# An attention and experts kernel: the first batch's position table loaded in one piece per block, between the key copies

## The chip, the cores and the metric

The kernel runs on one core of one Trainium2 chip. The metric is the time of one execution on the device, in microseconds (us). Less is better.

## The reference

The reference takes x (4 batches of 256 tokens, 128 features) and a context of the same shape. It adds causal attention with 16 heads of 8 features and a relative position term, and then a mixture of eight experts of which each token uses two:

```
q = layernorm(x) Wq + bq;  k = ctx Wk + bk;  v = ctx Wv + bv
attn = softmax(causal((q k^T + skew(q Er^T)) / sqrt(8)))
x = x + attn v
g = softmax(layernorm(x) gate), the two largest kept and divided by their sum
x = x + sum over e of g[e] * (relu(layernorm(x) W1[e] + b1[e]) W2[e] + b2[e])
```

`skew(q Er^T)` is the position term: the score of row i against column j takes row 255 - i + j of the table Er.

## The kernel before

**Attention in blocks.** The work of attention is cut into 32 blocks, `ORDER[n] = (b, k)`: four batches b, in each of them eight blocks k of 32 query rows. Block k looks at `32 * (k + 1)` keys. A block's 32 rows are four groups of 8 rows. For each group and each half of the heads one matmul of `scores(n)` (L855) gives the key term and the position term together: its left operand `q_mix` holds the queries twice, once laid out for the keys and once, in the other 64 partitions, for the table. Its right operand is the tile `windows`. In each of its two halves 64 partitions hold the keys and the other 64 hold the table of positions, shifted for the rows of that group. `window(k, g)` is the column at which block k's group g begins; block k takes `4 * 32 * (k + 1)` columns, so 128 columns for k = 0 and 1024 for k = 7.

**What fills `windows`.** Two kinds of transfer write it, both from SyncE's queue:

- `er_load(k0, k1)` (L584, L585) loads the table's columns of the blocks k0 up to k1 from HBM, one transfer for each half (64 partitions of float32). The table stays for all four batches, so it is loaded once. Which blocks go together is said by `ER_CHUNKS` (L193): blocks 0, 1 and 2 alone, then 3 and 4 together, then 5, 6 and 7 together. Each chunk has a semaphore of its own, named by its first block.
- `spread_keys(b, k)` (L589) copies batch b's keys from the tile `kT` to block k's columns, one transfer for each half, repeated for the four groups. This happens for each batch anew. Block 0 of the first batch is spread by ScalarE instead (L1214).

A piece of block k is 32(k + 1) KB in one half, for the table and for the keys alike: 64 KB for k = 1, 192 KB for k = 5, 256 KB for k = 7.

**The order on SyncE (L600 to L611).** It is written out by hand: x, the weights, the table for blocks 0, 1 and 2, the rest of x; then a wait for the first batch's keys (`k0_copied`); then the key copies for blocks 1 to 7 with the two larger loads of the table among them. After these come the key copies of the next batches (L613 to L617): the copies of (b + 1, k) wait until `scores` of (b, k) are done, since they write the same columns. Small loads (gate, route, b2) and the clearing of a scratch tensor (L628, 2 MB) stand among these.

**The order on TensorE (L1063 to L1081).** For each block: `scores(n)`, then `turn(n - 1)`, the transposes of the block before (L885), then one step of the preparation of the next batch (L786 to L817), and at some blocks `values` (L905). Before the first matmul, `scores(n)` waits (L844 to L849) for the table of its block (only in the first batch and only where a chunk begins with this block), for the keys spread for its block (`spread[k]`), and for the exponentials of block n - 2, which used the same bank. VectorE takes the row maxima (L1325, L1329) and copies the transposes (L1343), ScalarE takes the exponentials (L1166) and copies the rows of `q_mix` for the next batch (L1131, L1134), and GpSimd makes `q_expand` (L677).

The attention of all blocks is followed by the experts: rows gathered by GpSimd (L726), matmuls with the gathered rows (L971, L985), and the experts of the last two batches (L1025, L1040).

Of the kernel before, what the change touches and what calls it, by code (L numbers as in the profile page):

```python
# [42 lines left out]
PER_BATCH = S // BLOCK  # L43
# [55 lines left out]
def window(k, g):  # L99

    return GROUPS * BLOCK * k * (k + 1) // 2 + g * BLOCK * (k + 1)
# [88 lines left out]
VW = 32  # L190

WARM = (6, 2, 0, 2, 2, 0, 4, 4)
ER_CHUNKS = ((0, 1), (1, 2), (2, 3), (3, 5), (5, PER_BATCH))  # L193


PREP_AT = [[] for n in range(BLOCKS)]
# [18 lines left out]
def done_count(b, step):  # L215

    if b == 0:
        return FIRST_STEPS.index(step) + 1
    return len(FIRST_STEPS) + len(STEPS) * (b - 1) + STEPS.index(step) + 1


def copied_count(b, step):

    return done_count(b, step) - len(ROWS_STEPS) * b
# [17 lines left out]
def build(nc, t):  # L242
    ctx = ExitStack()
    with ctx:
# [6 lines left out]
        def sem(name):  # L251
            return ctx.enter_context(nc.semaphore(name))
# [125 lines left out]
        def weights(i):  # L378

            if i < IN_MIX:  # L380
                return mix_home[:, PACK * i:PACK * (i + 1)]
            i -= IN_MIX
            if i < IN_EXPAND:
                return expand_home[:, PACK * i:PACK * (i + 1)]
            half, at = divmod(i - IN_EXPAND, PER_HALF)
            return windows[:, half, PACK * at:PACK * (at + 1)]
# [10 lines left out]
        def store_operands(p):  # L397

            w = len(pair_tiles(p))
            return (t["ys"][2 * P * p:2 * P * p + P * w, :].rearrange("(s p) d -> p s d", p=P),  # L400
                    slots_home(2 * p, w).rearrange("p (s d) -> p s d", d=D))
# [56 lines left out]
        def head_operands(b, h):  # L458

            rows = slice(DH * h, DH * (h + 1))  # L460
            return (q_mix[rows, b % 2, h // HALF, :, :, h % HALF, :].rearrange("p s g r -> p (s g) r"),
                    qT[rows, :, :].rearrange("p s (g r) -> p (s g) r", r=ROWS))
# [8 lines left out]
        def spread_operands(b, k, half):  # L471

            keys = BLOCK * (k + 1)
            rows = slice(HP * half, HP * (half + 1))
            out = windows[rows, half, window(k, 0):window(k + 1, 0)].rearrange("p (g n) -> p g n", g=GROUPS)
            return out, kT[rows, b, 0:keys].unsqueeze(1).to_broadcast([HP, GROUPS, keys])
# [4 lines left out]
        const_loaded = sem("const_loaded")  # L481
        er_loaded = {k0: sem(f"er_loaded_{k0}") for k0, _ in ER_CHUNKS}
        mask_loaded = sem("mask_loaded")
# [90 lines left out]
        @block.sync  # L574
        def _(sp):
            x_in = t["x"].rearrange("b (s p) d -> p (b s) d", p=P)
            out = t["out"].rearrange("b (s p) d -> p (b s) d", p=P)
            sp.dma_start(x_sb[:, 0:2, :], x_in[:, 0:2, :]).then_inc(x_loaded, 16)
            sp.dma_start(wqkv[:, :], t["wqkv"]).then_inc(wqkv_loaded, 16)

            def er_load(k0, k1):

                c0, c1 = window(k0, 0), window(k1, 0)
                sp.dma_start(windows[HP:P, 0, c0:c1], t["er"][:, c0:c1]).then_inc(er_loaded[k0], 16)  # L584
                sp.dma_start(windows[0:HP, 1, c0:c1], t["er"][:, c0:c1]).then_inc(er_loaded[k0], 16)  # L585

            def spread_keys(b, k):
                for half in range(2):
                    sp.dma_start(*spread_operands(b, k, half)).then_inc(spread[k], 16)  # L589

            def diagonal(b):

                sp.wait_ge(prep_copied, copied_count(b, Q_T))
                for h in range(POOL_HEADS, H):
                    sp.dma_start(*head_operands(b, h)).then_inc(diagonal_loaded, 16)

            def store(b):
                sp.dma_start(out[:, 2 * b:2 * b + 2, :], x1[:, 2 * b:2 * b + 2, :]).then_inc(stored, 16)

            for k0, k1 in ER_CHUNKS[:3]:  # L600
                er_load(k0, k1)
            sp.dma_start(x_sb[:, 2:TILES, :], x_in[:, 2:TILES, :]).then_inc(rest_loaded, 16)
            sp.wait_ge(k0_copied, 1)
            spread_keys(0, 1)
            spread_keys(0, 2)
            er_load(*ER_CHUNKS[3])
            spread_keys(0, 3)
            spread_keys(0, 4)
            er_load(*ER_CHUNKS[4])
            for k in range(5, PER_BATCH):  # L610
                spread_keys(0, k)  # L611
            for n in range(BLOCKS - PER_BATCH):
                b, k = ORDER[n + PER_BATCH]  # L613
                sp.wait_ge(scores_done, n + 1)
                if n % PER_BATCH == 0:
                    sp.wait_ge(prep_copied, copied_count(b, K_LN_T))
                spread_keys(b, k)  # L617
                if b > 1 and k == DIAGONAL_AT:
                    diagonal(b)
                if n == 1:  # L620
                    sp.dma_start(gate_sb[:, :], t["gate"]).then_inc(gate_loaded, 16)
                if n == 3:
                    sp.dma_start(route[:, :], t["const_route"]).then_inc(route_loaded, 16)
                if n == 5:
                    sp.dma_start(b2_sb[:, :], t["b2"]).then_inc(b2_loaded, 16)
                if n == 8:
                    nothing = zeros[:, 0:512].bitcast(F32).unsqueeze(1).to_broadcast([P, E * TOKENS * D // P // 256, 256])
                    sp.dma_start(t["xs"].rearrange("(p r) d -> p (r d)", p=P).rearrange("p (r c) -> p r c", c=256),  # L628
                                 nothing).then_inc(slots_cleared, 16)

            sp.wait_ge(lane_ready, 1)
            sp.wait_ge(prep_done, done_count(B - 1, ROWS_3))
            sp.wait_ge(scores_done, (B - 1) * PER_BATCH)
            sp.wait_ge(rows_scattered, 16 * 2 * TOP * ROUTED)
            for i in range(SLOT_TILES):
                if i == IN_MIX + IN_EXPAND:
                    sp.wait_ge(scores_done, BLOCKS - 3)
                lane = sp.value_load(lane_at[0:1, i:i + 1], min_val=0, max_val=E - 1)
                sp.dma_start(weights(i), t["packed"][bass.ds(lane, 1), :, :].rearrange("e p f -> (e p) f")
                             ).then_inc(weights_loaded[i // 2], 16)  # L640
            for e0 in range(0, E, E // PACKED_PARTS):
                e1 = e0 + E // PACKED_PARTS
                sp.dma_start(packed[:, e0:e1, :], t["packed"][e0:e1].rearrange("e p f -> p e f")
                             ).then_inc(packed_loaded, 16)
            for p in range(PAIRS):
                sp.wait_ge(slot_out_copied, p + 1)
                sp.dma_start(*store_operands(p)).then_inc(slots_stored, 16)
            sp.wait_ge(added, E)
            store(ROUTED)
            for b in range(ROUTED):  # L650
                sp.wait_ge(combined, 2 * b + 2)
                store(b)
            sp.wait_ge(added, 2 * E)
            store(B - 1)
            sp.wait_ge(stored, 16 * B)
# [463 lines left out]
        def _(act):  # L1119
# [17 lines left out]
            def act_out(n):  # L1137

                for c, _, _ in units_of(n):
                    if by_act(n, c):  # L1140
                        u = TILE_OF[n]
                        act.wait_ge(turned, UNITS_BEFORE[n] + c + 1)
                        if u >= 2 and n == FIRST_BLOCK[u]:
                            act.wait_ge(pv_done, u - 1)
                        if n == FIRST_BLOCK[1]:
                            act.wait_ge(probs_zeroed, 2)
                        (out, src), = turned_operands(n, c)
                        act.activation(out, src, ACT.Copy).then_inc(act_copied, 1)  # L1148
# [526 lines left out]
```

## Time and profile before

| what | value |
|---|---|
| time, median of 3 runs | 175.15 us (172.84 to 176.12) |
| time of the profiled execution | 173.77 us |
| its span, first to last instruction | 171.6 us |
| TensorE busy | 154.7 us, 90% |
| VectorE busy | 118.1 us, 69% |
| ScalarE busy | 97.6 us, 57% |
| GpSimd busy | 74.9 us, 44% |
| mean granted TensorE clock | 0.999 of 2.4 GHz |

All positions in time below are microseconds from the start of the span. The profiled execution's time is its span and 2.2 us around it. A time that stands in a row as `x us to landing` is counted from the issue of the transfer on its queue until its semaphore was raised. In a profile, a letter q behind an engine (SPq) means its queue's sequencer, which issues transfers.

### The profile page before, as it was taken

What the parts mean: (1) busy time and instruction counts of PE and PEld (TensorE: products, weight loads), DVE (VectorE), ACT (ScalarE), POOL (GpSimd) and SP (SyncE); (2) the same over time, 40 slices, a digit from 0 to 9 for tenths busy, and PEclk for the clock granted to TensorE, in tenths of its full rate; (3) what the DMA queues carried; (4) which work ended last, traced back from release to release, by engine and by line L of the source; (5) the groups of instructions that cost most, each with busy time, mean ns of one, the idle gap of its engine ahead of it and who ended that gap; (6) DMA issues with size and microseconds to landing.
All of it is one profiled execution on the core that took longest, in us unless ns stands there. A gap on an engine that the chain in (4) does not pass through costs nothing.

```text
span 171.6 us, 4790 instructions
## 1 busy us (share of the span) xinstructions
PE 154.7 (90%) x1754; PEld 129.0 (75%) x1755; DVE 118.1 (69%) x392; ACT 97.6 (57%) x266; POOL 74.9 (44%) x80
## 2 busy tenths in 40 slices
PE   6887797999999999998988797888899999999993
PEld 3456576778887788886877685577799999889992
DVE  2398974486978597977699888947289436635722
ACT  2384686894596793596783645474435435335350
POOL 8139599820355500547844406777510007720000
PEclk9999999999999999999999999999999999999999
DMA  5869999998893699412896158899932211211101
GB/s 147 251 149 245 219 191 225 190 237 186 256 306 34 50 240 201 89 12 17 145 246 164 46 141 240 276 303 277 373 104 61 61 52 31 61 31 34 51 12 31
DMA packets 34887, 25.68 MB, mean 150 GB/s; under 512 B 13648, under 2 KB 31040, under 8 KB 34736
## 3 DMA queue, kind: packets, MB, share of 16 engines
q1 hardware_dynamic: 32896, 22.49, 53.3%
q0 software_dynamic: 1376, 2.14, 6.1%
q10 hardware_dynamic: 592, 0.74, 1.3%
q8 instruction: 14, 0.23, 0.6%
q14 instruction: 9, 0.07, 0.1%
HBM read 11.59 MB, written 4.13 MB: 92 GB/s over the span
## 4 chain that ended last, share of the span: by engine, by line
PE 54%; DVE 21%; DMA 7%; POOL 7%; issue 6%; ACT 2%; SPq 0%; DVEq 0%; POOLq 0%
PE sc L855 11%; PE sc L1040 8%; PE sc L1025 8%; PE pt L885 7%; DVE probsT L1343 5%; POOL ctxT L726 4%; DMA kT<-slot_in,row_at 4%; PE pt L985 3%; PE prep_ps L817 3%; DMA wqkv<-in_wqkv 2%; PE sc L971 2%; DVE neg_max L1329 2%; PE tile_ps L905 2%; ACT probs L1166 1%; DVE q_sb L1295 1%
## 5 line engine op out<-in xcount | busy, mean ns | idle before, releaser
L1166 ACT ACTIVATE probs<-sc,neg_max 128x32 f32<-128x32 f32 (+7 forms) x128 | 39.4, 378 | 29.5 <-DVE neg_max L1329 15.9
L855 PE MATMUL sc<-windows,q_mix 128*64 128x128 f32 (+7 forms) x512 | 41.1, 299 | 1.9 <-issue 1.2
L855 PEld LDWEIGHTS sc<-windows,q_mix 128*64 128x64 f32 x512 | 26.6, 137 | 9.9 <-issue 5.2
L1343 DVE COPY probsT<-pt 128x512 f32<-128x512 f32 (+3 forms) x48 | 24.4, 508 | 8.0 <-PE pt L885 7.3
L885 PE MATMUL pt<-wide,probs 128*128 128x128 f32 (+3 forms) x172 | 25.7, 282 | 3.6 <-ACT probs L1166 3.6
L677 POOL TENSOR_TENSOR q_expand<-q_sb,wide 128x512 f32<-128x512 f32 x14 | 15.4, 1120 | 27.9 <-DVE v_one L1288 22.2
L885 PEld LDWEIGHTS pt<-wide,probs 128*128 128x128 f32 (+3 forms) x172 | 17.8, 131 | 9.2 <-ACT probs L1166 5.3
L1203 ACT ACTIVATE hT<-sc,packed 128x256 f32<-128x256 f32 x32 | 13.4, 470 | 16.8 <-PE sc L1025 16.8
L1542 DVE SCALAR_TENSOR_TENSOR x<-sc,gates,x 128x128 f32<-128x128 f32 x32 | 9.7, 346 | 14.1 <-PE sc L1040 14.1
L1040 PEld LDWEIGHTS sc<-packed,hT 128*128 128x128 f32 x128 | 16.7, 191 | 1.0 <-ACT hT L1203 0.2
L1329 DVE TENSOR_REDUCE neg_max<-sc 128x4 f32<-128x128 f32 (+7 forms) x32 | 16.1, 502 | 1.7 <-PE sc L864 1.3
L1040 PE MATMUL sc<-packed,hT 128*128 128x128 f32 x128 | 17.0, 275 | 0.0
L1025 PE MATMUL sc<-xn2T,packed 128*128 128x256 f32 x64 | 16.7, 384 | 0.0
L1325 DVE TENSOR_REDUCE neg_max<-sc 128x2 f32<-128x256 f32 (+4 forms) x20 | 11.1, 553 | 5.8 <-PE sc L864 5.7
L757 POOL DMA_INDIRECT ctxT<-slot_out,result_at x8 | 7.7, 963 | 15.4 <-DMA slot_out<-xT 13.2
L864 PE MATMUL sc<-mask_bf 128*64 128x64 bf16 x128 | 12.8, 193 | 0.0
L905 PE MATMUL tile_ps<-probsT,v_one 128*32 128x128 f32 x384 | 12.1, 275 | 0.4 <-DVE attn L1351 0.4
L685 POOL TENSOR_TENSOR q_mix<-qT,wide 64x1024 f32<-64x1024 f32 x6 | 12.3, 2047 | 0.5
L1025 PEld LDWEIGHTS sc<-xn2T,packed 128*128 128x128 f32 x64 | 10.9, 191 | 1.1
L1148 ACT ACTIVATE probsT<-pt 32x512 f32<-32x512 f32 (+3 forms) x16 | 9.5, 592 | 3.9 <-PE pt L885 3.7
L905 PEld LDWEIGHTS tile_ps<-probsT,v_one 128*32 128x32 f32 x384 | 10.0, 110 | 1.6 <-issue 1.3
L697 POOL TENSOR_TENSOR rstd<-var_eps,minus_half 128x2 f32<-128x2 f32 x4 | 2.8, 711 | 18.4 <-DVE var_eps L1359 13.8
(187 smaller groups left out, 262.1 us busy)
## 6 DMA issues: line engine op xcount, KB each, us to landing
packed<-in_packed SPq DMA_DIRECT2D x4, 514.0 KB
windows<-kT SPq DMA_DIRECT2D x8, 256.0 KB
slot_in<-zeros SPq DMA_DIRECT2D x1, 2048.0 KB, 9.5
q_mix<-in_packed SPq DMA_DIRECT2D x7, 257.0 KB, 3.3
windows<-kT SPq DMA_DIRECT2D x8, 224.0 KB, 4.6
windows<-kT SPq DMA_DIRECT2D x8, 192.0 KB
windows<-in_er SPq DMA_DIRECT2D x2, 672.0 KB, 9.4
windows<-in_packed SPq DMA_DIRECT2D x5, 257.0 KB, 3.3
```

The lines of the kernel that those rows point to most:

```text
L677: last = pool.tensor_tensor(*expand_operands(s, half), ALU.mult)
L685: pool.tensor_tensor(*heads_operands(b, s, half, 0, P // ROWS), ALU.mult).then_inc(heads_ready, 1)
L855: pe.matmul(sc[n % 2][HP * half:HP * (half + 1), g, 0:keys], q_mix[:, b % 2, half, s, group, :, :].rearrange("p h r -> p (h r)"), windows[ ...
L864: mm = pe.matmul(sc[n % 2][HP * half:HP * (half + 1), g - 1:g + 1, keys - BLOCK:keys], mask_bf[:, 0:HP], masks.rearrange("p (g c) -> p g c ...
L885: mm = pe.transpose(pt[unit % 2][0:m * keys, i * P:(i + 1) * P], probs[:, n % 3, m * i * pitch(n) + key0:m * i * pitch(n) + key0 + m * key ...
L905: mm = pe.matmul(tile_ps[VW * q:VW * (q + 1), P * m:P * (m + 1)], v_one[:, 2 * b + c, 4 * m + q, :], probsT[:, s + c, 4 * m + q, :], start ...
L1025: mm = pe.matmul(h_ps[i % 2][:, c, :], packed[:, e, P * c:P * (c + 1)], tok, start=True, stop=True)
L1040: mm = pe.matmul(o_ps[i % 2][:, s, :], hT[:, (i + PAIRS) % HT_BUFS, c, s * P:(s + 1) * P], packed[:, e, HID + D * c:HID + D * (c + 1)], st ...
L1166: last = act.activation(probs[:, n % 3, g * pitch(n):g * pitch(n) + keys], sc[n % 2][:, g, 0:keys], ACT.Exp, bias=neg_max[:, n % 4, g:g + 1])
L1203: last = act.activation(hT[:, (i + PAIRS) % HT_BUFS, c, :], h_ps[i % 2][:, c, :], ACT.Relu, bias=packed[:, e, 2 * HID + c:2 * HID + c + 1])
L1329: dve.tensor_reduce(neg_max[:, n % 4, g0:], sc[n % 2][:, g0:, 0:keys], AX.X, ALU.max, negate=True).then_inc(max_ready, 1)
L1343: last = dve.tensor_copy(out, src)
```

## The change

It touches only the order of SyncE's transfers for the first batch, and the table that gives the chunks. The table for blocks 3 to 7 comes in five pieces, each directly ahead of the key copies of its block. Since `er_loaded` has a semaphore for each chunk, `scores` of blocks 4, 6 and 7 in the first batch now wait for their own piece of the table; before, the waits of blocks 3 and 5 stood for them. No byte is loaded more or less, and no instruction of a computing engine changes.

```diff
-ER_CHUNKS = ((0, 1), (1, 2), (2, 3), (3, 5), (5, PER_BATCH))
+ER_CHUNKS = tuple((k, k + 1) for k in range(PER_BATCH))
+ER_FIRST = 3
...
-            for k0, k1 in ER_CHUNKS[:3]:
+            for k0, k1 in ER_CHUNKS[:ER_FIRST]:
                 er_load(k0, k1)
             sp.dma_start(x_sb[:, 2:TILES, :], x_in[:, 2:TILES, :]).then_inc(rest_loaded, 16)
             sp.wait_ge(k0_copied, 1)
-            spread_keys(0, 1)
-            spread_keys(0, 2)
-            er_load(*ER_CHUNKS[3])
-            spread_keys(0, 3)
-            spread_keys(0, 4)
-            er_load(*ER_CHUNKS[4])
-            for k in range(5, PER_BATCH):
+            for k in range(1, PER_BATCH):
+                if k >= ER_FIRST:
+                    er_load(*ER_CHUNKS[k])
                 spread_keys(0, k)
```

On SyncE, before, the transfers from block 1's key copies on stand as follows (`windows<-in_er` is the table, with 64 partitions by columns; `windows<-kT` a key copy, 64 partitions by 4 groups by keys; x2 is both halves):

```order
L589 DMA windows<-kT 64x4x64 x2
L589 DMA windows<-kT 64x4x96 x2
L584 DMA windows<-in_er 64x1152
L585 DMA windows<-in_er 64x1152
L589 DMA windows<-kT 64x4x128 x2
L589 DMA windows<-kT 64x4x160 x2
L584 DMA windows<-in_er 64x2688
L585 DMA windows<-in_er 64x2688
L589 DMA windows<-kT 64x4x192 x2
L589 DMA windows<-kT 64x4x224 x2
L589 DMA windows<-kT 64x4x256 x2
L589 DMA windows<-kT 64x4x32 x2
```

Its last row is already block 0 of the second batch. In the changed kernel the same queue stands so from the second half of block 4's table on (ahead of it are block 3's table, 64x512 twice, block 3's keys, and the first half of block 4's table):

```order
L586 DMA windows<-in_er 64x640
L590 DMA windows<-kT 64x4x160 x2
L585 DMA windows<-in_er 64x768
L586 DMA windows<-in_er 64x768
L590 DMA windows<-kT 64x4x192 x2
L585 DMA windows<-in_er 64x896
L586 DMA windows<-in_er 64x896
L590 DMA windows<-kT 64x4x224 x2
L585 DMA windows<-in_er 64x1024
L586 DMA windows<-in_er 64x1024
L590 DMA windows<-kT 64x4x256 x2
L590 DMA windows<-kT 64x4x32 x2
```

The keys of block 5 (64x4x192) now have only the table of block 5 ahead of them and no longer that of blocks 6 and 7. The four table transfers have become ten, so the second batch's first copies (64x4x32) stand six transfers later on the queue.

## Rows read from the trace of the kernel before

**Rows 1.** The page: busy time, TensorE and DMA in 40 slices of 4.29 us
```profile
PE 154.7 (90%) x1754; PEld 129.0 (75%) x1755; DVE 118.1 (69%) x392; ACT 97.6 (57%) x266; POOL 74.9 (44%) x80
...
PE   6887797999999999998988797888899999999993
...
DMA  5869999998893699412896158899932211211101
```

**Rows 2.** The chain that ended last: start us, us, what
```profile
26.09 0.44 PE prep_ps L817 x4
26.53 1.25 issue
...
103.75 0.68 POOL rstd L697
...
116.00 7.63 DMA kT<-slot_in,row_at
```

**Rows 3.** Timeline of TensorE: start us, us, line, operation, [idle before <-releaser]
```profile
21.66 0.66 PE L855 MATMUL sc<-windows,q_mix 128*64 128x128 f32 x8
...
24.11 0.76 PE L855 MATMUL sc<-windows,q_mix 128*64 128x160 f32 x8
...
27.78 0.87 PE L855 MATMUL sc<-windows,q_mix 128*64 128x192 f32 x8 [1.25 <-issue]
...
31.25 0.60 PE L817 MATMUL prep_ps<-wide,q_expand 128*128 128x128 f32 x4
31.79 0.98 PE L855 MATMUL sc<-windows,q_mix 128*64 128x224 f32 x8
...
35.00 1.08 PE L855 MATMUL sc<-windows,q_mix 128*64 128x256 f32 x8
...
37.98 0.42 PE L855 MATMUL sc<-windows,q_mix 128*64 128x32 f32 x8
```

**Rows 4.** Timeline of SyncE's queue: start us, us of issue, what, how many
```profile
8.00 0.69 SPq L589 DMA_DIRECT2D windows<-kT  x1
...
11.37 0.60 SPq L585 DMA_DIRECT2D windows<-in_er  x1
...
15.39 0.60 SPq L585 DMA_DIRECT2D windows<-in_er  x1
16.03 10.87 SPq L589 DMA_DIRECT2D windows<-kT  x10
...
26.94 0.89 SPq L621 DMA_DIRECT2D gate_sb<-in_gate  x1
```

**Rows 5.** Issues at 8.00, 11.37, 15.39 and 18.05 us: KB, us to landing
```profile
windows<-kT SPq DMA_DIRECT2D x1, 64.0 KB, 2.5
...
windows<-in_er SPq DMA_DIRECT2D x1, 288.0 KB, 4.5
...
windows<-in_er SPq DMA_DIRECT2D x1, 672.0 KB, 10.5
...
windows<-kT SPq DMA_DIRECT2D x1, 224.0 KB, 11.7
```

**Rows 6.** Issues at 20.72, 22.30, 26.11 and 26.94 us, as above
```profile
windows<-kT SPq DMA_DIRECT2D x1, 32.0 KB, 10.8
...
windows<-kT SPq DMA_DIRECT2D x1, 32.0 KB, 10.2
...
windows<-kT SPq DMA_DIRECT2D x1, 64.0 KB, 7.0
...
gate_sb<-in_gate SPq DMA_DIRECT2D x1, 4.0 KB, 6.4
```

**Rows 7.** Timelines of ScalarE, VectorE and GpSimd around TensorE's idle time
```profile
27.38 0.59 ACT L1134 ACTIVATE q_mix<-prep_ps 64x512 f32<-64x512 f32 x1
29.31 0.73 ACT L1166 ACTIVATE probs<-sc,neg_max 128x192 f32<-128x192 f32 x2 [1.34 <-DVE neg_max L1325]
...
28.71 0.56 DVE L1325 TENSOR_REDUCE neg_max<-sc 128x2 f32<-128x384 f32 x1 [1.89 <-PE sc L864]
...
27.53 2.09 POOL L677 TENSOR_TENSOR q_expand<-q_sb,wide 128x512 f32<-128x512 f32 x2
```

**Rows 8.** SyncE's own waits up to 60 us: in total, times, longest
```profile
SPq L616 <- DVE xT L1272: 2.6, 1, 2.6
```

## The prediction

> **What bounds the kernel now.** I read the page first. TensorE is busy for 90% of the span and the 16 DMA engines are busy at 0.9 or more in most slices from the fourth to the tenth, 13 to 43 us, which is the attention of the first batch and the start of the second [rows 1]. So in this stretch two things can set the pace: TensorE, which mostly has no gap, or the one queue of SyncE. The chain that ended last tells which. From 21 us it runs along TensorE with one break: 26.53 to 27.78 us, called "issue", which means that no engine released the waiting instruction [rows 2]. The timeline of TensorE shows what waits there: the scores of block 5 (form 128x192) begin at 27.78 after 1.25 us of idle time, while block 3 (21.66), block 4 (24.11), block 6 (31.79), block 7 (35.00) and the second batch's block 0 (37.98) carry no idle mark [rows 3]. Of the things that block 5 waits for, the exponentials of block 3 were long done, so a transfer is left: its table or its keys.
>
> The queue and the landings say which. The second half of the table for blocks 5 to 7 is issued at 15.39 [rows 4] and lands 10.5 us later, at 25.9 [rows 5], before TensorE is free (26.53). The keys of block 5 are issued right behind it, and the second half of block 6's keys, issued at 18.05, lands at 18.05 + 11.7 = 29.75 [rows 5]. Block 5's keys must lie between, and their rows give no landing. I interpolate by bytes. The second half of the table for blocks 3 and 4 lands at 11.37 + 4.5 = 15.9 [rows 4, 5]. From there to 29.75 the queue delivers the keys of blocks 3 and 4 (256 + 320 KB), the table for 5 to 7 (1344 KB) and the keys of blocks 5 and 6 (384 + 448 KB): 2752 KB in 13.85 us, 199 KB per us. Block 5's keys are complete after 2304 KB, at 15.9 + 11.6 = 27.5. The scores start at 27.78. So TensorE waits for the keys of block 5, which stand behind 960 KB that block 5 does not need, the table of blocks 6 and 7 (2 x 224 + 2 x 256 KB).
>
> **What the change removes.** The keys of block 5 no longer stand behind those 960 KB. In the time in which the old queue had delivered the table of 3 and 4 (15.9), the new one delivers the table and keys of block 3 (512 KB) and 64 KB of block 4's table. To the end of block 5's keys there remain 256 + 320 + 384 + 384 = 1344 KB, 6.8 us at 199 KB per us: 22.7 us, 3.8 us before TensorE is free at 26.53. The issue is no limit: these keys are issued two transfers later than before, near 18, and an uncrowded transfer lands 2.5 us after its issue [rows 5]. The idle time goes whole: -1.25 us. Less than that would be left if another thing came last at 26.53. The nearest are these. ScalarE ends its copies at 27.38 + 0.59 = 27.97; its first exponentials of block 5 started at 29.31 and would start at 28.06, so its idle 1.34 us shrinks to 0.09. VectorE's first maxima at 28.71 came after 1.89 us of idle time. GpSimd's q_expand ends at 27.53 + 2.09 = 29.62 and is needed at 31.25 - 1.25 = 30.00 [rows 3, 7]. All three just fit, the tightest by 0.09 us; a loss of 0.1 us is what I allow. I take 1.2 us gained, between 0.9 and 1.25.
>
> **What it adds.** Four transfers of the table become ten: six more issues on SyncE, and six more transfers in the queue. The first twelve issues after 8.00 take 8 us until 16.03, 0.67 us each [rows 4], so six take 4.0 us. They hit three groups of work.
>
> Block 4: its keys are issued two transfers later, about 1.3 us. The bytes ahead of them and their own are 256 + 320 KB after 15.9, hence 18.8; needed at 24.11 [rows 3]. Cost nothing, covered by 5.3 us.
>
> Blocks 6 and 7: block 6 is complete 896 KB after block 5, at 27.2, and needed at 31.79 - 1.25 = 30.5. Block 7 is complete after another 1024 KB, at 32.3, as it was before, since the total ahead of it is the same; needed at 35.00 - 1.25 = 33.75. This is the thinnest cover, 1.4 us. What six more transfers cost in a full queue no row shows directly. From below it is nothing, and not a gain either, since the bytes ahead of block 7 are the same. From above: the gate, a transfer of 4 KB behind the second copy of 64 KB, lands at 26.94 + 6.4 = 33.3, and that copy at 26.11 + 7.0 = 33.1 [rows 6]; so a transfer in the full queue adds at most 0.2 us, six 1.2 us. Even then block 7 lands at 33.5, 0.2 us before its need. I take nothing; if every uncertain piece falls on the wrong side, up to 1 us of the gain is given back here.
>
> The second batch: its block 0 lands at 20.72 + 10.8 = 31.5 and 22.30 + 10.2 = 32.5 [rows 6]. Ten issues from 16.03 on take 10.87 us [rows 4], 1.09 each where 0.67 is the usual: SyncE is held up by the full queue there already, so the added issues fall largely into a time in which it could not have gone faster. If all 4.0 us were added, block 0's keys would land at 36.5, and they are needed at 37.98 - 1.25 = 36.7. It fits even so. Behind, SyncE catches up: it waits 2.6 us for VectorE's copy before the third batch's first copies [rows 8]. Cost nothing.
>
> **Whether the gain reaches the end.** From 27.78 on each step of the chain is released by an engine or by a transfer that an engine's result started. The longest wait for a transfer, 7.63 us at 116.00, begins with GpSimd's gathers, and these with its power at 103.75 [rows 2], which moves forward with the rest. Nothing in the chain is tied to a clock of its own. Hence the sum: 173.77 - 1.2 = 172.6 for the profiled execution. That one lies 1.4 us below the median of the three runs (175.15). The four times known (172.84, 173.77, 175.15, 176.12) have a mean of 174.5; less 1.2 this is 173.3, which I predict.
>
> **A rule against this change.** By the rows, a small transfer in a crowded queue costs at most 0.2 us. The Trainium skill, page "DMA: Bandwidth & Descriptors", section "Anatomy of one DMA", gives each transfer a fixed 2.0 us beside its bytes, and its section "Bandwidth" advises batching to 1 MiB or more; read as a cost for each transfer in turn, six more would be 12 us of queue. It was measured on the other descriptor path, and the gate's 0.2 us speaks against reading it so here.
>
> **The rivals.** *The gain is given back at block 7.* For it: the DMA engines are full, and the cover is 1.4 us by an interpolation. It decides when block 7 lands after 33.75. The loss is at most 1.25 us to the old state, giving 173.3 to 174.5. Chance 0.15.
>
> *Each transfer has a price of its own in the queue, and it becomes slower.* For it: an uncrowded copy of 64 KB takes 2.5 us [rows 5], and if 2 us of this blocked the queue, block 7 would land at 32.3 + 12 = 44.3 and be 10.5 us late; less the gain 9.3, so 183.8. The kernel is slower from the point at which block 7 lands after 35.00, that is from (35.00 - 32.3) / 6 = 0.45 us each. Against it: the gate's 0.2 us. Chance of any slowdown this way 0.07, of over 2% 0.03.
>
> *The change does nothing*, since block 5 in truth waits for something else. Against it: no engine ended work at 27.7 for it. 174.5. Chance 0.05.
>
> *More is gained than the idle time*, by the smaller load on the queue ahead of blocks 3 and 4 or by luck in later meetings of engines: 171.5 to 172.5. Chance 0.08. This leaves 0.65 for the forecast.
>
> **How the numbers follow.** The likeliest case is 173.3. The range holds the giving back (up to 174.5), the larger gain (171.5), and the runs' own scatter, 1.6 us to either side of the middle: 171.7 to 175.6. Two per cent is 3.5 us; about this much is what a measurement here can tell from no change. The forecast is 0.7% and lies within it, as do all rivals but the fixed price. Faster by over 2% would need three times the idle time: 0.03. Slower by over 2%: 0.03. Within: 0.94.
>
> **What the profile after would show.** Right: no idle time before block 5's scores, which begin near 26.5; block 6 near 30.5 and block 7 near 33.8, both without idle; the second batch's block 0 near 36.7; table transfers landing a few us after issue instead of 10.5. Wrong: a new idle time marked "issue" before block 7 or 6 (the queue), before the second batch's block 0 (SyncE's issues), or the 1.25 us gone at block 5 and the end not earlier, which would mean that a later wait took it.

## The result

| | before | after |
|---|---|---|
| time, median of 20 runs each | 172.95 us (171.59 to 176.99) | 171.33 us (170.33 to 175.83) |
| ratio after / before | | 0.9919, 95% interval 0.9897 to 0.9941 |
| time and span of the profiled execution | 173.77, 171.6 us | 171.84, 169.7 us |
| idle time of TensorE before block 5's scores | 1.25 us | none marked |

The change saves 0.8%, 1.4 us of 172.95 with an interval of 1.0 to 1.8. The forecast was 0.7%. The forecast time of 173.3 us and its whole range, which begins at 171.7, lie above the measured 171.33 all the same. The reason is the level from which the gain was taken away; the part on why tells it. Of the 20 runs of before, 7 lie between 175.15 and 176.99 and 13 between 171.59 and 173.63, and such a higher group is there after the change too (3 of 20); the ratios leave it out where a kernel has runs of both groups.

### The profile page after: what moved, and what is told of

It reads as the page before. It is cut to its first block, busy times and chain, and to the rows that moved or that the text cites. A ratio compares the mean times of both kernels' runs of the same rounds, so it can differ in the third digit from the quotient of the medians.

```text
span 169.7 us, 4796 instructions
## 1 busy us (share of the span) xinstructions
PE 153.8 (91%) x1754; PEld 128.4 (76%) x1755; DVE 117.9 (69%) x392; ACT 97.8 (58%) x266; POOL 75.0 (44%) x80
## 4 chain that ended last, share of the span: by engine, by line
PE 54%; DVE 22%; DMA 7%; POOL 7%; issue 6%; ACT 2%; ACTq 1%; DVEq 0%; POOLq 0%
PE sc L852 11%; PE sc L1037 8%; PE sc L1022 8%; PE pt L882 8%; DVE probsT L1340 6%; POOL ctxT L723 5%; DMA kT<-slot_in,row_at 4%; PE pt L982 3%; DMA ctxT<-in_ctxT 3%; PE prep_ps L814 3%; PE sc L968 2%; DVE neg_max L1326 2%; PE tile_ps L902 2%; ACT probs L1163 1%; DVE q_sb L1292 1%
```

## The profile after

The page, in its parts of [rows 1]:

```profile
PE 153.8 (91%) x1754; PEld 128.4 (76%) x1755; DVE 117.9 (69%) x392; ACT 97.8 (58%) x266; POOL 75.0 (44%) x80
...
PE   6687799999998999998988897888899999999993
...
DMA  5978999999893689413887168998932211111201
```

The seventh slice of TensorE, 26 to 30 us, has gone from 7 tenths to 9 or more; the DMA engines are as full as before. The places of [rows 3] in the timeline of TensorE, with lines that are three lower than before (block 5, 6, 7, and block 0 of the second batch):

```profile
25.59 0.60 PE L814 MATMUL prep_ps<-wide,q_expand 128*128 128x128 f32 x4
26.12 0.87 PE L852 MATMUL sc<-windows,q_mix 128*64 128x192 f32 x8
...
30.13 0.98 PE L852 MATMUL sc<-windows,q_mix 128*64 128x224 f32 x8
...
33.34 1.08 PE L852 MATMUL sc<-windows,q_mix 128*64 128x256 f32 x8
...
36.33 0.42 PE L852 MATMUL sc<-windows,q_mix 128*64 128x32 f32 x8
```

None of them has an idle mark. The four rows of scores each begin 1.65 to 1.66 us earlier than in before's profile. Of that, 1.25 us is the idle time; 0.33 was there already at block 0's scores (128x32), which need none of the moved transfers and begin at 12.43 here and at 12.76 in before's profile; less than 0.1 is left over. The start of this kernel differs by such amounts from one execution to the next, as the table of experiments shows. The gain is handed on: GpSimd's power and the wait for the gathers, [rows 2] before, are now

```profile
102.04 0.69 POOL rstd L694
...
114.28 7.42 DMA kT<-slot_in,row_at
```

1.71 us earlier, and 0.2 us shorter, which makes the 1.9 us of the two spans.

Landings after the issue, from the DMA view: the second half of block 5's table (issued 16.40), the second half of block 6's keys (20.93), the second half of block 7's table (22.36), and the two copies of the second batch's block 0 (24.44 and 25.30):

```profile
windows<-in_er SPq DMA_DIRECT2D x1, 192.0 KB, 4.9
...
windows<-kT SPq DMA_DIRECT2D x1, 224.0 KB, 6.8
...
windows<-in_er SPq DMA_DIRECT2D x1, 256.0 KB, 7.8
...
windows<-kT SPq DMA_DIRECT2D x1, 32.0 KB, 7.3
...
windows<-kT SPq DMA_DIRECT2D x1, 32.0 KB, 7.5
```

Block 5's table is there at 21.3, where its row in [rows 5] said 25.9. Block 6 is complete at 27.73, block 7's table at 30.16, and the second batch's block 0 at 31.74 and 32.80 (31.5 and 32.5 before).

## The experiments

The theory: TensorE waited for block 5's keys because 960 KB that block 5 does not need stood ahead of them; only the bytes ahead count, and the added transfers are hidden. The rivals: finer pieces help by themselves; each transfer has a price of its own; the wait is a latency and not a matter of bytes.

In this table "start" is the time at which block 0's scores begin in the profiled execution, and "idle" is what TensorE waits before the scores of the blocks named. The row "after" rests on 20 runs of it, "block 5 alone", "split, not moved", "split 3 and 4, again" and "before, filled start" on 12 each, the others on six, and "keys of 6 first", "twenty" and "forty" on only four.

| run | transfers of the table for 3 to 7 | start | idle, us | ratio to before (95%) |
|---|---|---|---|---|
| before | 4 | 12.76 | block 5: 1.25 | |
| after | 10 | 12.43 | none | 0.9919 (0.9897 to 0.9941) |
| block 5 alone | 6 | 12.65 | none | 0.9932 (0.9889 to 0.9975) |
| split, not moved | 10 | 11.39 | block 5: 1.17 | 1.0001 (0.9966 to 1.0036) |
| split 3 and 4, first | 6 | 15.35 | none | 1.0111 (1.0024 to 1.0198) |
| split 3 and 4, again | 6 | 12.59 | block 5: 2.21 | 1.0016 (0.9972 to 1.0060) |
| keys of 6 first | 4 | 15.27 | block 5: 0.32 | 1.0204 (1.0128 to 1.0280) |
| keys of 6 first, again | 4 | 15.66 | block 5: 0.49 | 1.0145 (1.0086 to 1.0204) |
| twenty | 20 | 12.17 | 6: 1.45, 7: 0.48 | 1.0030 (0.9970 to 1.0090) |
| forty | 40 | 11.95 | 4: 2.28, 5: 3.15, 6: 1.87, 7: 3.67 | 1.0829 (1.0764 to 1.0895) |
| context second | 10 | 11.35 | none | 0.9852 (0.9814 to 0.9891) |
| context second, table late | 10 | 11.86 | 5: 0.20, 6: 0.24, 7: 2.00 | 0.9982 (0.9937 to 1.0028) |
| before, filled start | 4 | 12.61 | block 5: 1.63 | 1.0014 (0.9973 to 1.0055) |
| context second, filled | 10 | 12.54 | none | 0.9841 (0.9778 to 0.9903) |

**Block 5's table alone.** From the kernel before:

```diff
-ER_CHUNKS = ((0, 1), (1, 2), (2, 3), (3, 5), (5, PER_BATCH))
+ER_CHUNKS = ((0, 1), (1, 2), (2, 3), (3, 5), (5, 6), (6, PER_BATCH))
...
             er_load(*ER_CHUNKS[4])
-            for k in range(5, PER_BATCH):
-                spread_keys(0, k)
+            spread_keys(0, 5)
+            er_load(*ER_CHUNKS[5])
+            spread_keys(0, 6)
+            spread_keys(0, 7)
```

> From before, only block 5's table is cut out of the last chunk (chunks 3-4, 5, 6-7) and the keys of block 5 come right behind it; 3-4 stays one load, 6-7 one load. Two transfers more than before, not six. Theory (the gain is that block 5's keys no longer stand behind the 960 KB of the table of blocks 6 and 7): the whole gain, no idle time of TensorE before block 5's scores, ratio to before 0.992, keys of block 7 as late as ever. Rival (the gain comes from the finer pieces of all five blocks, which keep the queue evenly fed): at most half of it, 0.996 to 1.0.

Block 5 in the timeline:

```profile
26.36 0.87 PE L857 MATMUL sc<-windows,q_mix 128*64 128x192 f32 x8
```

and in the DMA view (KB, us from issue to landing) the second half of block 5's keys (issued at 16.53) and of block 7's (21.63):

```profile
windows<-kT SPq DMA_DIRECT2D x1, 192.0 KB, 6.7
...
windows<-kT SPq DMA_DIRECT2D x1, 256.0 KB, 10.2
```

Block 5's keys land at 23.23, 3.1 us before TensorE gets there, and block 7's at 31.83. Ratio 0.9932: the whole gain within the interval, with two transfers more and blocks 6 and 7 still one load. The interval reaches 0.9975, so it is the vanished idle time and not the ratio that speaks against the rival. The other four transfers of the change are not needed for the gain.

**The same ten pieces in the old order.** From the changed kernel:

```diff
-                if k >= ER_FIRST:
+                if k in (3, 4):
                     er_load(*ER_CHUNKS[k])
+                if k == 5:
+                    for chunk in ER_CHUNKS[5:]:
+                        er_load(*chunk)
```

> The changed kernel with all ten pieces, but the pieces of blocks 6 and 7 stand ahead of block 5's keys, as their bytes did before. The number of transfers and the sizes of their packets are those of the changed kernel, the bytes ahead of block 5's keys those of before. Theory: the idle time before block 5's scores comes back with 1.25 us, up to 1.5 for four later issues, ratio 1.000. Rival (cutting the large loads is what helps, not the order): no idle time, 0.992.

Block 5, and the second half of its keys (issued at 19.82):

```profile
26.34 0.87 PE L855 MATMUL sc<-windows,q_mix 128*64 128x192 f32 x8 [1.17 <-issue]
```

and in the DMA view (KB, us from issue to landing):

```profile
windows<-kT SPq DMA_DIRECT2D x1, 192.0 KB, 6.4
```

The keys land at 26.22 and TensorE starts at 26.34: the wait ends with the keys. The gain is gone (1.0001). Between this run and the changed kernel only the order differs, so the order makes the gain and the cutting does not.

The start of this profile is 1.04 us earlier than the changed kernel's, but that does not make the wait: the first key copy is issued at 6.44 here, and block 5's keys land 19.8 us later, as in before (19.7, if they landed just ahead of 27.78); in the changed kernel (first key copy at 7.67, scores at 26.12) they had landed after at most 18.5 us. The early start is also why this one execution took 171.27 us, less than the changed kernel's 171.84, in spite of its wait; the median of its 12 runs is 172.40.

**Only the chunk of blocks 3 and 4 split**, blocks 5 to 7 as before:

```diff
-ER_CHUNKS = ((0, 1), (1, 2), (2, 3), (3, 5), (5, PER_BATCH))
+ER_CHUNKS = ((0, 1), (1, 2), (2, 3), (3, 4), (4, 5), (5, PER_BATCH))
...
             spread_keys(0, 3)
+            er_load(*ER_CHUNKS[4])
             spread_keys(0, 4)
-            er_load(*ER_CHUNKS[4])
+            er_load(*ER_CHUNKS[5])
```

> From before, only the chunk of blocks 3 and 4 is split, each piece ahead of its own keys; blocks 5 to 7 stay one load ahead of block 5's keys. Two transfers more. Theory: nothing is gained, since TensorE did not wait for blocks 3 or 4; the idle time of 1.25 us before block 5's scores stays, within 0.3 us, ratio 1.000. Rival (finer pieces by themselves help): 0.995 or less.

The first profile shows no wait at block 5, but the ratio is 1.0111. Its block 0 begins at 15.35. From 6.5 to about 14 us TensorE's matmuls take much longer than in the other profiles. The queries' transposes and four products behind them show it:

```profile
9.34 0.69 PE L801 MATMUL pt<-wide,q_sb 128*128 128x128 f32 x2 [0.76 <-DVE q_sb L1296]
...
10.68 1.06 PE L770 MATMUL tile_ps<-wqkv,ctxT 128*128 128x128 f32 x4
```

In the second run's profile of the same program they are short:

```profile
8.51 0.44 PE L801 MATMUL pt<-wide,q_sb 128*128 128x128 f32 x2 [0.77 <-DVE q_sb L1296]
...
9.21 0.61 PE L770 MATMUL tile_ps<-wqkv,ctxT 128*128 128x128 f32 x4
```

A TensorE that reaches block 5 only at 30.37 finds its keys there, and the ratio sets late starts against clean ones. Hence the run again:

> The kernel with only the chunk of blocks 3 and 4 split, again: in its first profile TensorE ran at half pace until 14 us, so it reached block 5 four us later than in before's profile and the keys were there. Theory: with a start at full pace the idle time before block 5's scores is 1.25 us again (within 0.5 us), and the time is that of before, ratio 1.000 within 0.004. Rival (two transfers more cost over 1%, as the first runs' 1.011 would say): 1.008 or more.

Its timeline, at block 5's scores and the matmuls of `values` behind them:

```profile
28.57 0.87 PE L856 MATMUL sc<-windows,q_mix 128*64 128x192 f32 x8 [2.21 <-issue]
...
30.43 1.94 PE L906 MATMUL tile_ps<-probsT,v_one 128*32 128x128 f32 x32
```

The idle time is back, but 2.21 us and not the 1.25 (within 0.5) that was expected. The two added transfers stand ahead of the large load at a time when the queue is not yet full, so the large load's second half is issued at 16.55 against 15.39, with a start 0.17 earlier: 1.3 us later, its two issues. Counted from the first key copy, block 5's scores begin after 20.7 us (28.57 less 7.83) here, against 19.8 in before: 1 us more for two transfers. That is no firm price. In the run "before, filled start" below, which has the transfers of before, the same count is 20.2, and in "split, not moved", with six transfers more than before ahead of block 5's keys, it is 19.9. The time, 1.0016, cannot tell 1 us from nothing either.

**Block 6's keys ahead of block 5's.** From the kernel before, twice:

```diff
-            for k in range(5, PER_BATCH):
+            for k in (6, 5, 7):
```

> The kernel before with the key copies of block 6 ahead of those of block 5, so 448 KB more stand ahead of block 5's keys. Theory (the queue delivers about 199 KB per us and the wait is counted in bytes): block 5's keys come 2.25 us later, TensorE's idle time before its scores grows from 1.25 to 3.5 us, ratio 1.013. Rival (the wait is the latency of one crowded transfer, whatever stands ahead): the two transfers just change places and the idle time grows by at most 1.3 us, the two issues: ratio below 1.008.

> The kernel with block 6's keys ahead of block 5's, again, for the same reason: its first profile too had the slow start. Theory: with a start at full pace block 5's keys land near 30.0 and TensorE waits 3.5 us, ratio 1.013; with the slow start 0.3 us. Rival (latency, not bytes): 1.008 or less.

Both profiles had the late start again, so an idle time of 3.5 us was not seen. The second one's block 5, and the landing of the second half of its keys (issued at 18.61):

```profile
31.25 0.87 PE L855 MATMUL sc<-windows,q_mix 128*64 128x192 f32 x8 [0.49 <-issue]
```

and in the DMA view (KB, us from issue to landing):

```profile
windows<-kT SPq DMA_DIRECT2D x1, 192.0 KB, 12.5
```

The keys land at 31.11, and TensorE starts 0.14 later. Counted from the first key copy (8.00 in before, 8.57 here, taken from the shift of the large load, 14.71 to 15.28) that is 22.5 us; before's keys, which must have landed just before 27.78, took 19.7. In the first profile the same count is 22.4. So 448 KB more ahead cost 2.8 us, 160 KB per us, where 199 gave 2.25. Bytes count, at a somewhat lower rate, and the landing is later by more than the 1.3 us that the rival allowed. The times, 1.0204 and 1.0145, don't show it: all ten runs lie above 175, which both the late start and a wait of 3.5 us behind a clean start would give (172.95 and 2.25 us are 175.2), and only the two profiled ones are known to be late. On the time this experiment is inconclusive.

**More transfers.** From the changed kernel, each piece of blocks 3 to 7 cut by columns into 2 (or 4), and the waits on them raised to match:

```diff
+                pieces = 2 if k0 >= ER_FIRST else 1
+                width = (window(k1, 0) - window(k0, 0)) // pieces
+                for i in range(pieces):
+                    c0 = window(k0, 0) + width * i
+                    c1 = c0 + width
...
-                    pe.wait_ge(er_loaded[k], 32)
+                    pe.wait_ge(er_loaded[k], 64 if k >= ER_FIRST else 32)
```

The cut stands for the two `dma_start` of before, now inside the loop; with four parts the wait is for 128.

> The changed kernel with each piece of the table for blocks 3 to 7 cut into two by columns: twenty transfers in place of ten, the same bytes. Theory (a transfer more costs SyncE an issue of 0.66 us and the queue nothing while it is full): block 7's keys are issued 6.6 us later, at 30.3, and land about 32.8, against a need at 33.3; the same time as the changed kernel within 0.4 us, ratio 0.992 to 0.995. Rival (each transfer costs the queue a fixed part of a us): ten more at 0.45 us would bring 4.5 us, ratio 1.01 or more.

> The same with four parts for each piece: forty transfers. Theory: SyncE's issues become the bound. Thirty issues more than the changed kernel at 0.66 us are 19.8 us; block 5's keys (18 issues more) are issued at 18.2 + 11.9 = 30.1 and land near 32.5 against a need at 26.1: 6.4 us of idle time; block 6 six transfers later, 4.0 us more, and block 7 again 4.0, each against 4.0 and 3.2 us of work between: so some 7 to 8 us lost in all, ratio 1.035 to 1.04. Rival (issuing runs ahead of the queue anyway, only the bytes count): ratio below 1.0.

Twenty transfers, blocks 6 and 7, with the landings of the second halves of their keys (issued at 25.99 and 30.41):

```profile
31.40 0.98 PE L856 MATMUL sc<-windows,q_mix 128*64 128x224 f32 x8 [1.45 <-issue]
...
35.16 1.08 PE L856 MATMUL sc<-windows,q_mix 128*64 128x256 f32 x8 [0.48 <-issue]
```

and in the DMA view (KB, us from issue to landing):

```profile
windows<-kT SPq DMA_DIRECT2D x1, 224.0 KB, 5.3
...
windows<-kT SPq DMA_DIRECT2D x1, 256.0 KB, 4.7
```

Block 7's keys are issued at 30.4 as expected, but land 4.7 us later and not 2.5, at 35.1. Block 6's land at 31.29, after eight added transfers and with a start 0.26 earlier; in the changed kernel it was 27.73. That is 3.8 us, 0.48 for each. The gain is used up: 1.003. My expectation of 0.992 to 0.995 was wrong: for these eight the price was about what the rival had named (0.45), though its ratio of 1.01 was not reached (interval 0.997 to 1.009), as the cover of blocks 6 and 7 took up the rest.

Forty transfers (the four waits of TensorE, and one of the 48 KB pieces):

```profile
25.67 0.77 PE L856 MATMUL sc<-windows,q_mix 128*64 128x160 f32 x8 [2.28 <-DMA windows<-kT]
...
32.58 0.91 PE L856 MATMUL sc<-windows,q_mix 128*64 128x192 f32 x8 [3.15 <-issue]
...
40.12 0.98 PE L856 MATMUL sc<-windows,q_mix 128*64 128x224 f32 x8 [1.87 <-issue]
...
47.07 1.98 PE L856 MATMUL sc<-windows,q_mix 128*64 128x256 f32 x8 [3.67 <-issue]
```

and in the DMA view (KB, us from issue to landing):

```profile
windows<-in_er SPq DMA_DIRECT2D x1, 48.0 KB, 2.2
```

Here the queue is empty between transfers (2.2 us from issue to landing), and SyncE issues one after the other, 0.64 us each. The four waits sum to 11.0 us, against a sum of 7 to 8 expected, which left out block 4. The ratio is 1.083 and not 1.035 to 1.04: 14 us are lost. A part of what the waits leave over is the granted clock, which fell behind three of them (see the last section). What a transfer more costs is therefore its issue, as soon as the queue has drained.

**The start.** The idea, first what is needed first, applied to the first loads. From the changed kernel:

```diff
-            act.dma_start(bias_all[:, :, :].rearrange("p i d -> p (i d)"), t["bias"].partition_broadcast(P)
-                          ).then_inc(bias_loaded, 16)
             act.dma_start(ctxT[:, 0:S], t["ctxT"][:, 0:S]).then_inc(ctx_loaded, 16)
+            act.dma_start(bias_all[:, :, :].rearrange("p i d -> p (i d)"), t["bias"].partition_broadcast(P)
+                          ).then_inc(bias_loaded, 16)
```

> The changed kernel with the first batch's context issued ahead of the broadcast bias on ScalarE's queue. In the changed kernel's trace TensorE waits 0.56 us for the context, until 6.43, and VectorE uses the bias at 5.82. If the order on the queue sets the landing, as it does for block 5's keys, the context lands some 0.5 us earlier and the bias 0.5 later, needed only for the queries at 7.7: 0.3 to 0.5 us gained against the changed kernel, ratio to before 0.989. Rival: the bias then holds the queries and nothing is gained, 0.992.

The wait for the context in the changed kernel's timeline:

```profile
6.43 0.70 PE L1056 MATMUL sc<-ctxT,wqkv 128*128 128x256 f32 x2 [0.56 <-DMA ctxT<-in_ctxT]
```

In the run with the context second, the same product, and the landings of the context (issued at 1.20, landed at 4.6) and of the bias (1.68, 5.6):

```profile
5.19 0.60 PE L1056 MATMUL sc<-ctxT,wqkv 128*128 128x256 f32 x2
```

and in the DMA view (KB, us from issue to landing):

```profile
ctxT<-in_ctxT ACTq DMA_DIRECT2D x1, 128.0 KB, 3.4
bias_all<-in_bias ACTq DMA_DIRECT2D x1, 128.0 KB, 3.9
```

No wait for it, block 0 at 11.35, and 170.40 us median with all six runs between 170.03 and 170.51: 0.9852 against before. With the filler run below, which has the same order (0.9841), this is the fastest version tried. It beats the changed kernel's 0.9919 by 0.0067; the two were measured at different times, each against before, and their intervals do not overlap.

That is 1.2 us, where 0.3 to 0.5 were expected, and its cause is not shown. The wait of 0.56 us explains at most half. The start of 11.35 cannot be put down to the order: "split, not moved", with the bias first, starts at 11.39, and "context second, filled", with the context first, at 12.54. What the two early starts share is that TensorE's matmuls come to full pace before 5 us, in the changed kernel only near 6, and in "context second, filled" near 7.

The same with `ER_FIRST = 1`, so that the table of blocks 1 and 2 is loaded late too:

> As the one with the context second, and the table of blocks 1 and 2 too comes only between the key copies, so that the queue is emptier while the weights and the context load. If bytes ahead count at the start as they do later: the context lands up to 0.5 us earlier again. The price: four issues of 2.6 us and 192 KB move behind the first keys; block 7's keys come 1 us later, against a need that has 1 to 2 us of cover. Ratio to before 0.986 if both hold, 0.992 or worse if block 7 then waits.

The timeline at block 7, and the landing of the second half of its keys:

```profile
35.45 1.08 PE L852 MATMUL sc<-windows,q_mix 128*64 128x256 f32 x8 [2.00 <-issue]
```

and in the DMA view (KB, us from issue to landing):

```profile
windows<-kT SPq DMA_DIRECT2D x1, 256.0 KB, 9.0
```

The context did land 0.4 us earlier again (at 4.2), but block 0 began at 11.86 and not earlier. Block 7's keys, their second half issued at 26.37, land at 35.37, and TensorE waits 2.00 us. Four issues and 320 KB (2 x 64 + 2 x 96, not the 192 that I had written) moved behind the first keys, into the full stretch of the queue, give the gain back, at block 7, the place that the rival of the gain given back had named.

**A filled start.** One more filler matmul between the first two products, in the kernel before and in the version with the context second:

```diff
             pe.matmul(sc[0][:, 2, 0:D], centre[:, :], wqT[:, :], start=True, stop=True).then_inc(wq_done, 1)
+            keep_clock(1)
```

> The kernel before with one more filler matmul (128x512 of zeros, bf16) on TensorE between the first product of the weights and the wait for the context, where the changed kernel's trace shows 0.56 us and the slow-start ones 0.63 us of idle time. Theory (the executions of 175 to 177 us are those in which TensorE is still at half pace from 6.5 to 14 us, and an idle moment at the start decides it): no run above 174.5, matmuls at full pace from 6 us on, median near 172.5. Rival (the slow start has another cause): three in ten runs stay above 175.

> The changed kernel with the context issued ahead of the bias (170.4 us measured for that alone) and the filler matmul too. If the context lands first anyway, the filler only stands in its way: at 0.2 to 0.4 us of TensorE's time, 170.4 to 170.8. Rival (the filler brings full pace earlier): 170.0.

In the kernel before, one of 12 runs is at 174.81, above the 174.5 of the theory, and none is higher; of the 23 runs of before beside it 3 are above 175. The ratio is 1.0014. So few runs show nothing either way. The profiles speak against an idle moment as the cause: the changed kernel waits 0.56 us at the start, and this run waited 1.00 us for the weights, and both came to full pace early, this one already ahead of the filler. With the context second the filler changes nothing that can be told (0.9841 and 0.9852).

The run in the kernel before has one more use. Its transfers are those of before, and its profile has the row that before's lacked, the landing of block 5's keys (second half, issued at 16.54):

```profile
28.01 0.87 PE L855 MATMUL sc<-windows,q_mix 128*64 128x192 f32 x8 [1.63 <-issue]
```

and in the DMA view (KB, us from issue to landing):

```profile
windows<-kT SPq DMA_DIRECT2D x1, 192.0 KB, 11.4
```

The keys land at 27.94 and TensorE starts 0.07 later. The idle time is 1.63 us where before's profile has 1.25: so much differs between two executions with the same transfers.

## Why the prediction was right or wrong

- *TensorE waits for block 5's keys, behind the table of 6 and 7.* Right. Cutting out block 5's table alone removes the wait, and the same pieces in the old order bring it back with 1.17 us; there the keys' landing (26.22) stands 0.12 us before TensorE's start, and in the run "before, filled start", with before's own transfers, 0.07 before it.
- *Block 5's keys at 22.7 us.* The landing has no row in the changed kernel. It lies after its table's 21.3; from there to the end of block 6's keys (27.7) are 1280 KB, 200 KB per us, which puts block 5's keys at about 23.2 (an estimate), and in the run with block 5 alone they landed at 23.23. So they came about half a us later than forecast, which the cover of 3.8 us took up.
- *The cover at block 5.* ScalarE ends its copies for the next batch at 27.65 and begins block 5's exponentials in the same moment, so its idle 1.34 us of [rows 7] is used up to nothing, as the 0.09 left in the forecast had said, and costs nothing yet.
- *Blocks 6 and 7, at 27.2 and 32.3.* Block 6 came at 27.73. Block 7 came before 33.34, as no wait stands in the row, and its table at 30.16. How much of the cover of 1.4 us was left has no row; in the run with the context second the keys landed 2.1 us behind the table (28.8 and 30.9), which here would be 32.3 (an estimate), as forecast, and leave 1 us.
- *The second batch untouched.* Right: block 0 at 31.74 and 32.80, needed at 36.33. The six issues did fall where SyncE had been held up: block 0's first copy is issued 3.7 us later (24.44 against 20.72), the gate only 0.6 later (27.50 against 26.94).
- *The gain reaches the end.* Right: every later row stands 1.65 to 1.9 us earlier, 0.33 of it from the start. The forecast of 1.2 us was measured as 1.4 with 1.0 to 1.8.
- *The price of a transfer, at most 0.2 us.* Right for the change, on thin ground. Behind the six added transfers the second batch's block 0 lands 0.2 to 0.3 us later than before, with a start 0.33 earlier: 0.1 us for each. But the reading from the gate assumed that transfers land in the order of issue, and they do not: a copy issued behind the gate, at 27.88, landed at 33.0, ahead of it. And the price holds only while the queue is full. With smaller pieces it drains, and a transfer ahead then delays what is behind it by 0.48 us (twenty) up to its whole issue of 0.64 (forty). In the run with twenty this brought 1.9 us of waiting.
- **The step that failed** is the level: "The four times known (172.84, 173.77, 175.15, 176.12) have a mean of 174.5; less 1.2 this is 173.3". Two of the four are of the higher group, which is 7 in 20 and not one in two. The median of 20 runs is 172.95. With that, the same gain gives 171.75; measured are 171.33. Of the miss of 2.0 us, 1.55 is the level and 0.4 the gain: the two medians differ by 1.6 us and not by 1.2. Half of the 0.4 is gain by the ratio too (1.4), the rest comes with the higher group, which is smaller after the change. The sum for the profiled execution, 172.6, was nearer (171.84, of which 0.33 is the earlier start); before's profile was a clean start, and the sum should have stayed on it.
- *The range* was built on the same level, and not soundly. Its lower end is the forecast less 1.6, 171.7, though the text says that it holds the larger gain, 171.5; its upper end, 175.6, is no sum of the terms named (174.5 and 1.6 are 176.1). The measured 171.33 lies 0.4 us below it.
- *The rivals.* The one nearest in number, more gain than the idle time (171.5 to 172.5), is not borne out: a gain of 1.4 us with 1.0 to 1.8 is not told from the idle time of 1.25. That its number came near is the level again.

## What to carry to other kernels

Where several consumers come one after the other, order a queue by when each piece is needed: a bulk load put ahead of a small one delays it by all its bytes, and this is seen as an idle time marked "issue" with no engine as releaser. Split only as far as the order needs (two transfers more did here what six did), for each transfer costs up to its issue of 0.64 us once the queue has drained. And take the level of a forecast from the execution that was profiled, whose start can be seen, or from one group of the times, not from a mean over times that fall into two groups.

## What was not expected of the hardware

**Slow matmuls at the start.** In three of the profiles ("split 3 and 4, first" and both of "keys of 6 first") TensorE's matmuls took about 1.6 to 1.7 times as long from about 6 to 14 us (0.69 against 0.44 us for a pair of 128x128, 1.06 against 0.61 for four), block 0 began at 15.3 to 15.7 and not near 12.5, and the times were 175.35, 176.83 and 176.63. It is the same program in both runs of "split 3 and 4". The clock record of a trace begins only where this pace ends: its first entry, 1.00, stands at 14.27, 13.55 and 13.63 us in these three, and between 4.21 and 7.37 us in the eleven others (before 7.31, after 5.79). A view of the granted clock prints 1.00 ahead of the first entry as well; there the durations tell, and not that number. The Trainium skill, page "TensorE: Matmul & The Clock Gate", section "Part 1: The HAM clock gate (the "warmup" mystery)", says that the number of first matmuls at the lower clock varies between runs of one kernel. The traces agree, and here the late ones cost about 3 us at block 0.

**Granted clock after a wait.** In the second run with blocks 3 and 4 split, behind the wait of 2.21 us, the clock fell. The windows view (PE busy, PEld, DVE, ACT, POOL, granted clock, DMA share, GB/s):

```profile
28.00:30.00 2.00, 1.43 (x18) 1.43 (x20) 0.49 (x1) 0.00 (x0) 1.92 (x3) 0.93 1.15 221
30.00:32.00 2.00, 2.00 (x38) 1.48 (x34) 0.62 (x2) 0.73 (x2) 1.92 (x2) 0.50 1.35 202
32.00:34.00 2.00, 2.00 (x20) 1.61 (x12) 0.63 (x1) 0.79 (x2) 1.50 (x1) 0.72 1.07 176
```

At 0.50, 1.2 GHz, the 32 matmuls of the values took 1.94 us, against 1.08 in the changed kernel, and from block 5's scores to block 6's it took 5.57 us, against 4.01: the wait cost 1.6 us more than its length. With forty transfers it fell to 0.50 likewise at the end of the waits of 2.28, 3.15 and 3.67 us or just behind (block 7's first eight in 1.98 us, against 1.08), and not behind that of 1.87; nor did it behind the 2.00 us of the run with the table late.

The higher times of before seem to be of both kinds. Of its 57 runs beside the experiments, 14 lie above 174.5 us. Five of these have a mean granted clock of 0.987 to 0.990, as the execution with the wait of 2.21 us had (0.990); the nine others have 0.998 to 1.000, as the profiles with the late start had (0.998 to 1.000). All faster runs have 0.996 or more. None of the 14 has a profile, so this is not shown.

**Transfers of one queue do not land in the order of issue.** In before's profile a copy of 64 KB issued at 24.03 landed at 32.1, ahead of the one of 32 KB issued at 22.30 (32.5, [rows 6]), and in the changed kernel a copy of 64 KB issued later, at 26.18, landed at 32.38, before the one of 32 KB issued at 25.30 (32.80).

**What a small transfer costs.** A piece of 48 KB lands 2.2 us after its issue in an empty queue, and yet such pieces follow one another every 0.64 us. The Trainium skill, page "DMA: Bandwidth & Descriptors", section "Anatomy of one DMA — SWDGE (gpsimd) path", gives about 2.0 us beside the bytes and says that most of it is the receipt of the last write. The trace agrees on the size, though the page's figure is for transfers issued by GpSimd and these are SyncE's; what the time consists of no run here shows. It is a latency: each transfer pays it, but side by side and not in turn, as the rule against this change would have had it.
